# Attention on one core: transposes and value matmuls moved one unit further behind the scores

**Profile.** The page is one execution under the profiler, slowest core; times in us unless marked ns, Lnnn a source line. Parts: engine busy times, 40 slices in busy tenths (PEclk is TensorE's granted clock), DMA queues, the critical chain, the costliest instruction groups (busy, mean ns, idle before and its releaser), DMA issues. The chain is left out here.

```text
span 1612.0 us, 30668 instructions
## 1 busy us (share of the span) xinstructions
PE 1473.5 (91%) x8307; PEld 1216.8 (75%) x8307; DVE 1011.8 (63%) x2577; ACT 649.4 (40%) x1806; POOL 785.8 (49%) x876
## 2 busy tenths in 40 slices
PE   0779879899979999999899999989999999899998
PEld 0658757688868888888788788768888888787777
DVE  8534565277757777777653278657777777535443
ACT  1011123176645555555411266545555555322211
POOL 7922142165666666766440166666666667200300
PEclk9879979999989999999999999989999999999999
DMA  3540021410047777777521410067777777411201
GB/s 110 190 164 1 12 99 59 138 52 33 26 131 207 209 208 208 206 208 207 160 68 39 138 47 26 26 180 201 211 209 204 207 208 207 145 52 30 92 26 39
DMA packets 190472, 200.88 MB, mean 125 GB/s; under 512 B 26483, under 2 KB 150547, under 8 KB 189140
## 3 DMA queue, kind: packets, MB, share of 16 engines
q1 hardware_dynamic: 163396, 118.31, 24.0%
q0 software_dynamic: 27024, 81.95, 17.5%
HBM read 189.59 MB, written 10.57 MB: 124 GB/s over the span
## 5 line engine op out<-in xcount | busy, mean ns | idle before, releaser
L1522 POOL DMA_INDIRECT vb<-in_vrows,vidx x256 | 246.8, 964 | 116.6 <-issue 68.1
L1667 DVE CUSTOM_DVE_ANT_0 smin<-sps,mask 128x576 f32<-128x576 f32 x256 | 193.6, 756 | 153.6 <-PE sps L1546 135.0
L1574 PE MATMUL ops<-pT,vb 128*128 128x128 f32 x2048 | 270.2, 275 | 0.0
L1409 POOL TENSOR_TENSOR qc<-qc,qs 128x256 f32<-128x256 f32 x160 | 158.5, 1011 | 223.4 <-DVE qs L1389 223.2
L1619 ACT COPY pT<-tps 128x512 f32<-128x512 f32 x256 | 149.8, 585 | 284.8 <-PE tps L1556 255.6
L1574 PEld LDWEIGHTS ops<-pT,vb 128*128 128x128 f32 x2048 | 248.7, 192 | 0.0
L1517 POOL DMA_INDIRECT kq<-in_kpages,kidx x186 | 188.2, 1012 | 87.9 <-POOL vidx L1510 50.1
L1630 ACT ACTIVATE pm<-smin,low 128x544 f32<-128x544 f32 x256 | 191.8, 749 | 37.2 <-DVE low L1667 36.3
L1544 PE MATMUL sps<-kq 128*128 128x288 f32 x512 | 172.9, 420 | 9.8 <-DMA kq<-in_kpages 6.2
L1556 PE MATMUL tps<-cst,pm 128*128 128x128 f32 x1024 | 157.0, 276 | 8.7 <-DVE pm L1687 7.7
L1275 PE MATMUL pq<-wh,x3h 128*128 128x512 f32 x384 | 158.8, 414 | 4.3 <-PEq L173 4.3
(11 more groups left out here) (332 smaller groups left out, 2714.9 us busy)
## 6 DMA issues: line engine op xcount, KB each, us to landing
kq<-in_kpages SPq DMA_DIRECT2D x832, 64.0 KB
kq<-in_wqkv SPq DMA_DIRECT2D x48, 256.0 KB, 3.1
toep<-scratch_kpad SPq DMA_DIRECT2D x16, 512.0 KB, 4.7
worw<-in_wo SPq DMA_DIRECT2D x28, 256.0 KB, 2.7
rtab<-scratch_ropetab SPq DMA_DIRECT2D x2, 2048.0 KB, 10.8
scratch_vnew<-qc SPq DMA_DIRECT2D x64, 64.0 KB, 1.8
vn<-scratch_vnew SPq DMA_DIRECT2D x64, 64.0 KB, 1.9
vb<-in_vrows,vidx POOLq DMA_INDIRECT x256
```

The source lines that it names most:

```text
L1409: half = pool.tensor_tensor(cos_part[:, :, o], cos_part[:, :, o], sin_part[:, :, 1 - o], ALU.add)
L1522: pool.indirect_dma_start(vb[:, s, c, :], None, vrows, bass.IndirectOffsetOnAxis(vidx[:, s, c:c + 1], 0)).then_inc(v_in[s], 16)
L1574: last = pe.matmul(ops[:, s, h * P:(h + 1) * P], vb[:, s, c, h * HD:(h + 1) * HD], pT[:, us, c * P:(c + 1) * P], start=(h == 0 and c == 0) ...
L1667: dve.tensor_tensor_reduce(out=sm[:, us, :].rearrange("p (j n) -> p j n", j=2), in0=sps[:, us, :, 0:CA], in1=mask[:].rearrange("p (j n) -> ...
```

**Old kernel.**

| what | value |
|---|---|
| median time, 3 runs | 1618.76 us (1616.82 to 1623.93) |
| profiled execution: time, span | 1613.79 us, 1612.0 us |
| PE, DVE, ACT, POOL busy | 91%, 63%, 40%, 49% of the span |
| mean granted TensorE clock | 0.969 |
| window 560 to 620 us (attention): PE, DVE, ACT, POOL busy | 59.32, 45.40, 31.90, 41.80 us |
| same window: granted clock, DMA share, rate | 1.00, 0.72, 208 GB/s |
| PE idle before the first score matmul (L1544) | 9.8 us, of it 6.2 for `kq` page loads |
| POOL idle before the value gathers (L1522), whole span | 116.6 us |

**Task.**

```python
kc = k_cache[block_table].reshape(bsz, L, HK, D)
vc = v_cache[block_table].reshape(bsz, L, HK, D)
k_all = jnp.concatenate([kc, k], axis=1)
v_all = jnp.concatenate([vc, v], axis=1)
valid_c = jnp.arange(L)[None, :] < cache_seqlens[:, None]
valid = jnp.concatenate([valid_c, jnp.ones((bsz, seqlen), dtype=bool)], axis=1)
...
scores = jnp.einsum('bqhd,bkhd->bhqk', q, k_all) * SCALE
scores = jnp.where(valid[:, None, None, :], scores, -1e+30)
probs = jax.nn.softmax(scores, axis=-1)
o = jnp.einsum('bhqk,bkhd->bqhd', probs, v_all)
```

**Change tried.** TensorE now runs scores of unit u, transposes of u-3 and values of u-4. The once-a-batch `turn_fresh` and `values_fresh` also stand one unit later, and ScalarE's and VectorE's programs follow in the same order. Buffer counts stay as they are.

```diff
@@ tensor
                     scores(i, m, first)
-                    if not (first and m < 2):
-                        turn((m - 2) % NU, u - 2)
-                    if m % HH == 1 and not (first and m < HH):
+                    if not (first and m < 3):
+                        turn((m - 3) % NU, u - 3)
+                    if m % HH == 2 and not (first and m < HH):
                         turn_fresh(j * 2 + 1 - m // HH, 1 - m // HH)
-                    if not (first and m < 3):
-                        values(i if m >= 3 else i - 1, (m - 3) % NU, u - 3)
-                    if m % HH == 2 and not (first and m < HH):
+                    if not (first and m < 4):
+                        values(i if m >= 4 else i - 1, (m - 4) % NU, u - 4)
+                    if m % HH == 3 and not (first and m < HH):
                         values_fresh(j, 1 - m // HH)
@@ tensor, after the loop
+            turn(NU - 3, U - 3)
+            values(NB // 2 - 1, NU - 4, U - 4)
             turn(NU - 2, U - 2)
@@ scalar
+                    if not (first and m < 3):
+                        keep((m - 3) % NU, u - 3)
                     if not (first and m < 2):
-                        keep((m - 2) % NU, u - 2)
                         act.wait_ge(rv_ready, u - 1)
...
+            keep(NU - 3, NB * HH - 3)
@@ vector
-                    if m % HH == 1 and not (first and m < HH):
+                    if m % HH == 2 and not (first and m < HH):
                         keep_fresh(j * 2 + 1 - m // HH)
-                    if m % HH == 3 and not (first and m < HH):
-                        out(j * 2 + 1 - m // HH, 1 - m // HH)
+                    if m % HH == 0 and not first:
+                        out(b - 2, s)
...
+            out(NB - 2, 0)
             keep_fresh(NB - 1)
```

**Forecast.** The prediction took TensorE as the busy engine in the attention phases (59.3 of 60 us), with 0.2 us slack for SyncE's key loads. Late keys cost 65 us, less 10 us saved: +55 us, so 1672 us, range 1632 to 1698.

**Effect.** Run time went up by 5.7%.

The changed kernel takes 1716.6 us (median of 5 runs, 1704.17 to 1719.7) against 1619.44 us before (5 runs): a ratio of 1.0572, with a 95% interval of 1.0546 to 1.0598. It is slower by 97 us, where 1672 us and a range of 1632 to 1698 were forecast: the direction was right, the size too small. The profiled execution has a span of 1702.4 us (before 1612.0) and a mean granted TensorE clock of 0.953 (before 0.969).

What follows compares the result with a forecast made beforehand.

Steps and rivals of the forecast that it cites:

- The saving: TensorE in both attention phases: transposes stop waiting for VectorE's scaled probabilities, about 10 us saved.
- the keys about 2.1 us late: SyncE's queue: fresh matmul about 2.3 us later, slack 0.2 us; about 1.05 us a batch, 65 us over some 62 batches.
- the forecast sum: Both attention phases: 65 us for late keys less 10 us saved, +55 us, so 1672 us.
- The strongest way to the other side: SyncE's pages land faster, keys in time, only saved waits remain: 1608 us; chance 0.11 for faster by over 0.5%.
- GpSimd's gathers move by the same unit: GpSimd's queue: key gathers stand behind value gathers whose release moves one unit later; no separate size given.

**Why the prediction was right in its direction and too small in its size.**

The main cause: the change puts the once-a-batch matmul with the new values, and the last value matmul of a batch, one unit later, and the loads that wait for them stand in their queues ahead of the next batch's keys. The keys then come late for every second batch. TensorE's idle time before the first score matmul rose from 9.8 to 80.6 us. This is shown, not only argued: the kernel before, with its order of work untouched and only these releases held back, took 1710.8 us against the changed kernel's 1716.6, with 82.3 us of that wait; and the changed kernel with the pages put ahead of the new values' load took 1649.9 us. The delay is not made up, since SyncE, which issues the pages, had no time to spare: over the 679.5 us of the two attention phases it waited 8.8 us before the change and 100.6 us after it, and the phases grew by 88.3 us. A second cost came with the waits: after 19 of 33 of them TensorE's granted clock was 0.50 to 0.63 over the next 4 us.

Point by point:

- *The saving was put at about 10 us, from the transposes' wait for VectorE.* Right: 8.7 us of TensorE's idle time before the transposes became 0.
- *The new values' load, and the key pages behind it, start one unit later, which leaves the keys about 2.1 us late, once in two batches; 65 us over 62 batches.* Right in mechanism and nearly in size: in the stretch of the trace shown, waits of 2.31 and 2.50 us stand before every second batch, and the idle time before the scores grew by 70.8 us. With the 8.7 us saved, TensorE's idle grew by 61.9 us; the forecast sum was 55.
- *The sum was +55 us, 1672 us.* Wrong: the measured difference is +97 us. The step that failed is the sum itself, which had one cost for a wait, its length. The term it lacks is TensorE's clock, which it put at nothing without a reason. After idles of 2.3 to 2.5 us the granted clock was 0.58 and 0.64 over the next 4 us, and the same matmul pair took 1.32 us and not 0.65. In the profiled execution that is 26.4 us of longer busy time in the attention phases (688.6 against 662.2), at a granted clock of 0.95 and 0.93 where it had been 0.99; against the 655.3 us that the same records took in the changed kernel with the pages put ahead, at 0.99, it is 33.3 us. It counts in full, since the slow matmuls delay the matmul that SyncE waits for: two batches took 24.3 us with a slow stretch and 22.8 without, at the same wait. With three unused matmuls in place of most of each idle, and the keys as late as in the changed kernel, the kernel took 1679.4 us: 37 us less, close to the 1672 us that were forecast without the clock. The rest of the 97 us: the waits were some 6 us more than counted, and the profiled execution (span 1702.4 us, mean granted clock 0.953) is the fastest of five; the one at the median had a clock of 0.945. A slip of 2 us stands in the forecast itself, as 1618.76 and 55 are 1674 and not 1672; it decides nothing.
- *The strongest way to the other side was that SyncE catches up while TensorE waits, so that the keys are in time: 1608 us.* SyncE does catch up while TensorE waits, but only by enough to spare every other batch; the key waits grew from 9.8 to 80.6 us.
- *GpSimd's gathers move by the same unit.* Right, and they are close behind: with the pages put ahead of the new values' load and nothing else altered, the wait was still 55.6 us, now mostly for the key gathers. Most of those waits were 1.0 to 1.8 us long and the clock stayed at 0.99, so that kernel took 1649.9 us.
- The alternative, that the longer lag costs in the engines' own order of work, is ruled out as the main cause by the kernel before with only the releases held back (1710.8 us). There the releases were held some 0.5 us longer than in the changed kernel, so a remainder of up to about 15 us, an estimate, is not excluded.

What stays open: with both load orders altered (pages ahead of the new values' load, key gathers ahead of value gathers) the changed kernel took 1642.5 us, still 23 us above the kernel before. SyncE waited 31.5 us in its two phases against 8.8 before, mostly for the score matmuls that free a key buffer, and that is about the size of what is left. Its scores started 3.9 us after the last page was issued and not 2.05 us, while value gathers were being issued; that the gathers slow the pages is a reading of the trace and was not isolated.

**What to carry to other kernels.**

Moving work further behind in a software pipeline also moves the releases that its buffers give, and with the buffers as they are each load that waits for them starts later; follow the queue that issues it, since every load that stands behind it, needed or not by that work, moves too. Check the slack from release to need over the whole queue (here 12.5 us, where a batch takes 10.3 us) before counting on the wait that a longer lag saves. Ask also whether the issuing queue has any time to spare: here it waited 8.8 us in 679.5, so nearly every wait that it was given made the kernel longer. Where a new wait on TensorE results, count more than its length: matmuls after it may run at half rate.

**What the runs showed of the hardware.**

- In the changed kernel a wait of TensorE of 2.3 us was followed by 3.9 us at a granted clock of 0.58, but another, of 2.71 us, by 4 us at 1.00. Of 33 waits of over 1 us, 19 (2.00 to 4.32 us long) were followed by 4 us at 0.50 to 0.63, and 14 (1.02 to 3.39 us long) by 4 us at 1.00. The busy time of the same matmuls was 26 us more than in the kernel before and 33 us more than in the changed kernel with the pages put first, where the clock was 0.99; filling the wait with unused matmuls won 37 us on the median.
- Issuing is not small beside moving: in the changed kernel 13 page loads of 64 KB took SyncE 6.54 us to issue, 0.50 us each, with 3.35 us more between the end of the new values' load and the first page, where a batch takes TensorE 10.3 us. The Trainium skill, in "DMA: Bandwidth & Descriptors", Issuing engines are not separate DMA queues, calls the sequencer's time to start a DMA usually small beside the DMA itself. For one load that is so here, 0.50 us against the 1.9 us in which the new values' load, of the same 64 KB, landed; but the issues add up one behind the other, and in this case the queue's own 10.2 us are most of the 12.5 us from the release to the scores.
- Putting key gathers ahead of value gathers alone made the changed kernel slower (1738.1 against 1716.6 us), and with the pages also put ahead of the new values' load it brought 7.5 us (1649.9 to 1642.5): in this kernel the worth of a load order depended on which queue was last.
